# Four result regions with accumulating scatters, and TensorE in the last sum

## The chip, the cores and the metric

The kernel runs on one core of one Trainium2 chip. The metric is the device time of one execution in microseconds (us). Before the change it is 475.52 us, the median of three runs that lie between 475.23 and 477.07 us.

## The reference, cut to what matters

Two layers, each of the form `x = x + s * silu(f)`, work on 1024 tokens of 256 numbers. In the second layer `s` is an attention and `f` is a mixture of experts with 64 experts and a shared expert. Each token goes to its six best experts. The part that matters here is how the experts' rows come back to their tokens:

```python
topk_w, topk_idx = jax.lax.top_k(scores, TOP_K)          # TOP_K = 6
...
buf = jnp.zeros((E, C, D)).at[se, pos_c].add(x[st])      # E = 64 experts, C = 192 slots, D = 256
g = jnp.einsum('ecd,efd->ecf', buf, w_gate)
u = jnp.einsum('ecd,efd->ecf', buf, w_up)
eo = jnp.einsum('ecf,edf->ecd', jax.nn.silu(g) * u, w_down)
gathered = eo[se, pos_c] * weight
y = jnp.zeros_like(x).at[st].add(gathered)               # six rows are added into each token
return y + shared_swiglu(hidden_states)
...
x = x + s * silu(y_and_shared)
```

## The kernel before

The first half of the kernel (layer 0, the attention of layer 1, the routing, the shared expert) is not touched but for a constant and the size of a zero fill. Each token's row is sent to six slots in `slots`, a buffer in HBM with 192 slots per expert, by indirect scatters (line 499). A row carries, beside its 256 numbers, its weight and a number that says where the result goes: `k * 1024 + token - 65536`, made by the `iota` in line 463.

Then 32 pairs of experts follow. A loop of eight turns does four pairs in each turn (`UNROLL = 4`, so pair `q + u` in a turn, u from 0 to 3). For one pair:

- SP loads the weights into a ring of four places and the slots' rows into four buffers. Loads of pair n+4 are issued as soon as pair n has left their place (lines 419 to 427).
- TensorE computes gate and up (line 885), transposes the next pair's rows (line 797) and computes down (lines 903, 904). ScalarE takes the SiLU (line 667), VectorE multiplies (lines 1218, 1221).
- ScalarE weighs the result of each expert into `ye` (line 678).
- VectorE copies each row's destination into `target` and its weight into `weight` (lines 1196, 1198). It does so for the next pair, between two pairs of its products, and before it writes there it waits until the pair four back has landed (`s_added`, line 1193).
- GpSimd (POOL) scatters the rows (`put`, lines 506 to 519): one indirect DMA of up to 128 rows for an expert with no more than 128 rows, two DMAs for an expert with more. Slots that hold no row have a destination out of bounds and are left out. Each row of 1 KB is written to its own place of `parts`, 6 regions (one per k) of 1024 rows in HBM, set to zero at the start.
- POOL then waits for landings (`landed`, lines 521 to 534): for both experts of a pair it loads the expert's number of rows, waits for its DMA's semaphore, and then raises `s_added`. In a turn it does `put(0)`, `put(1)`, `put(2)`, `landed(0)`, `put(3)`, `landed(1)`, `landed(2)`, `landed(3)`.

All of POOL's instructions stand in one queue, and its register loads and branches take their time there as well. ScalarE waits for `s_added` before it overwrites a `ye` that was scattered four pairs earlier (line 675).

After the last pair, SP waits until all is landed (line 431) and loads `parts` in eight DMAs, one for each tile of 128 tokens, 768 KB each (line 434). VectorE adds for each tile the regions 3 to 5 onto 0 to 2 in one instruction (line 1246), then for each quarter (two tiles) adds three regions to the shared expert's result (line 1248). ScalarE takes the SiLU (line 690), VectorE multiplies it by the attention's result (line 1237), POOL adds it to x (line 550; in the last quarter VectorE does, line 1240), and SP stores the quarter (line 440).

Of the kernel before, what the change touches and what calls it, by code (L numbers as in the profile page):

```python
# [15 lines left out]
P = 128  # L16
F32 = mybir.dt.float32
# [39 lines left out]
TURNS = PAIRS // UNROLL  # L57
QUARTERS = 4
FAR = 65536.0
STRUCK = -2.0  # L60
# [10 lines left out]
def program(nc, x_d, wqkv_d, wout_d, lut_d, gidx_d, uidx_d, didx_d, wq_d, wk_d, wv_d, wo_d,  # L71
            gate_d, wgu_d, wda_d, wdc_d, shg_d, shu_d, shd_d, out_d, stage=2):
    ctx = ExitStack()
    with ctx:
# [75 lines left out]
        rdc = [ring[:, u, 1920:2176] for u in range(UNROLL)]  # L150
        parts = R[:, 0:NT * TOPK * D].rearrange("p (t k d) -> p t k d", t=NT, k=TOPK)
        zeros = sb("zeros", [P, 2 * ROW])
# [114 lines left out]
        s_gate1 = sem("s_gate1")  # L267
        s_mul = sem("s_mul")
        s_res = sem("s_res")
        s_res_last = sem("s_res_last")  # L270
        s_out = sem("s_out")
# [41 lines left out]
        slots = nc.dram_tensor("slots", (E * CAP, ROW), F32, kind="Internal").ap()  # L313
        parts_d = nc.dram_tensor("parts", (TOPK * N, D), F32, kind="Internal").ap()

        slots_p = slots.rearrange("(q e s) r -> q e s r", e=2, s=CAP)
        parts_t = parts_d.rearrange("(k t p) d -> p t k d", p=P, k=TOPK)
        SCAT = NT * TOPK
# [39 lines left out]
        def _(sp):  # L358
# [10 lines left out]
            if stage == 0:  # L369
# [8 lines left out]
                         zeros[:].unsqueeze(1).broadcast_to((P, RP // 2, 2 * ROW))).then_inc(s_fill, 16)  # L378
            PR = TOPK * N // P
            sp.dma_start(parts_d.rearrange("(p a b) r -> p a (b r)", p=P, b=2),  # L380
# [54 lines left out]
            for i in range(QUARTERS):  # L435
                if i < QUARTERS - 1:
                    sp.wait_ge(s_res, i + 1)
                else:
                    sp.wait_ge(s_res_last, 1)
                sp.dma_start(out_t[:, quarter[i]], x_sb[:, quarter[i]]).then_inc(s_out, 16)  # L440
# [3 lines left out]
        def _(pool):  # L444
# [9 lines left out]
            if stage:  # L454
# [7 lines left out]
                          allow_small_or_imprecise_dtypes=True)  # L462
                pool.iota(token[:], pattern=[[P, NT], [N, TOPK]], base=-int(FAR), channel_multiplier=1,
                          allow_small_or_imprecise_dtypes=True).then_inc(s_cst1, 1)
# [41 lines left out]
            def put(e, pair, u):  # L506

                def rows_of(first, rest):
                    pool.wait_ge(s_ya, 2 * pair + (e + 3))
                    for j, m, s in ((0, first, s_add[u][e]), (1, rest, s_more[u][e])):  # L510
                        if m:
                            pool.sem_inc(s_go)
                            pool.indirect_dma_start(  # L513
                                out=parts_d, in_=ye[0:m, u, e, j],
                                out_offset=bass.IndirectOffsetOnAxis(ap=target[0:m, u, e, j:j + 1], axis=0),
                                in_offset=None, bounds_check=TOPK * N - 1, oob_is_err=False
                            ).then_inc(s, 16)

                by_size(pool, full_number(pool, pair, e) > 0, rows_of)
# [16 lines left out]
            def body(q, turn, last):  # L536
                for u in range(UNROLL):
                    for e in range(2):
                        put(e, q + u, u)
                    if u >= 2:  # L540
                        landed(q + (u - 2), u - 2, turn + 1)
                for u in (UNROLL - 2, UNROLL - 1):
                    landed(q + u, u, turn + 1)

            pool.sem_inc(s_added, 4)
            turns(pool, body)
            for i in range(QUARTERS - 1):
                ts = slice(2 * i, 2 * i + 2)
                pool.wait_ge(s_mul, i + 1)
                pool.tensor_tensor(x_sb[:, ts], x_sb[:, ts], parts[:, ts, 0], ALU.add).then_inc(s_res, 1)  # L550

# [141 lines left out]
        def _(pe):  # L693
# [216 lines left out]
            turns(pe, body)  # L910

        @block.vector
        def _(dve):
# [267 lines left out]
            def take_slots(u, uses, n, added, full):  # L1181
                b = u % 2
                for e in (1, 0):
                    def take(first, rest):
# [9 lines left out]
                        for j, m in ((0, first), (1, rest)):  # L1194
                            if m:
                                dve.tensor_scalar(target[0:m, u, e, j:j + 1], xe[0:m, u, e, j, D:D + 1], FAR, None,
                                                  ALU.add)
# [36 lines left out]
            def finish(i):  # L1234
                ts = quarter[i]
                dve.wait_ge(s_gate1, i + 1)
                dve.tensor_tensor(parts[:, ts, 0], shared[:, ts], mixed[:, ts], ALU.mult).then_inc(s_mul, 1)
                if i == QUARTERS - 1:
                    dve.wait_ge(s_mul, QUARTERS)
                    dve.tensor_tensor(x_sb[:, ts], x_sb[:, ts], parts[:, ts, 0], ALU.add).then_inc(s_res_last, 1)  # L1240

            half_k = TOPK // 2
            for i, ts in enumerate(quarter):
                for t in range(2 * i, 2 * i + 2):
                    dve.wait_ge(s_part[t], 16)
                    link(dve.tensor_tensor(parts[:, t, 0:half_k], parts[:, t, 0:half_k], parts[:, t, half_k:TOPK], ALU.add))  # L1246
                for k in range(half_k):
                    ins = dve.tensor_tensor(shared[:, ts], shared[:, ts], parts[:, ts, k], ALU.add)  # L1248
                    if k < half_k - 1:
                        link(ins)  # L1250
                ins.then_inc(s_fin, 1)
                if i > 0:
                    finish(i - 1)
            finish(QUARTERS - 1)


# [32 lines left out]
```

## Time and profile before

| what | value |
|---|---|
| median of three runs | 475.52 us |
| the profiled execution: its own time | 477.7 us |
| its span, from the first to the last instruction | 475.9 us |
| TensorE (PE) busy | 402.4 us, 85% of the span |
| VectorE (DVE) busy | 272.7 us, 57% |
| GpSimd (POOL) busy | 208.1 us, 44% |
| ScalarE (ACT) busy | 146.9 us, 31% |
| mean granted TensorE clock | 0.945 |

The profiled execution takes 2.2 us more than the median of the runs, of which 1.8 us lie outside its span. Times in the rows count from the start of the span. A wait or a register instruction of an engine's sequencer does not count as busy; in the chain of waits the sequencers appear as POOLq or SPq.

### The profile page before, as it was taken

The page shows a single profiled execution, that of the slowest core. Times are in us where ns is not written, and L with a number is a line of the kernel's source. Part 1 is how long each engine was busy: PE and PEld are TensorE (multiplying, and loading weights), DVE is VectorE, ACT ScalarE, POOL GpSimd, SP SyncE. Part 2 cuts the span into 40 slices and gives each one's busy share as a digit, 9 for nine tenths or more (in the row PEclk, how much of TensorE's full clock was granted, in tenths as well). Part 3 has the DMA queues.
Part 4 walks back from the last instruction along what each step waited for, and adds up shares of the span by engine and source line. Part 5 has one row for each costly group of instructions (what it writes and reads, how often), then busy time and mean ns, then how long its engine had stood idle before and what let it go on. Part 6 is the DMA issues. An engine that isn't in the chain of part 4 may idle for free.

```text
span 475.9 us, 8942 instructions
## 1 busy us (share of the span) xinstructions
PE 402.4 (85%) x1974; PEld 284.3 (60%) x1975; DVE 272.7 (57%) x687; ACT 146.9 (31%) x295; POOL 208.1 (44%) x216
## 2 busy tenths in 40 slices
PE   0999985999899989699979999999999999994000
PEld 0544332433477546347868988998889888983000
DVE  4999999999896798812113333333323333330395
ACT  1870011111104664410213433443444333432010
POOL 8999930002540217777703434343443444434031
PEclk9999999799999999899989999999999999998555
DMA  7999999000301002322235997899789977801881
GB/s 256 349 331 337 351 405 284 10 0 1 121 0 45 17 11 94 108 97 83 88 107 169 270 281 241 283 320 281 260 253 299 270 234 252 261 18 47 269 282 66
DMA packets 51548, 88.65 MB, mean 186 GB/s; under 512 B 6604, under 2 KB 30916, under 8 KB 51520
## 3 DMA queue, kind: packets, MB, share of 16 engines
q1 hardware_dynamic: 45520, 76.78, 51.3%
q0 software_dynamic: 5856, 11.54, 7.1%
q8 instruction: 12, 0.20, 0.2%
q14 instruction: 16, 0.13, 0.1%
q10 hardware_dynamic: 144, 0.01, 0.0%
HBM read 56.75 MB, written 35.73 MB: 194 GB/s over the span
## 4 chain that ended last, share of the span: by engine, by line
PE 52%; DVE 24%; POOL 9%; issue 8%; DMA 4%; POOLq 1%; ACT 1%; SPq 0%; DVEq 0%; ACTq 0%
PE ps L885 20%; DVE W L983 10%; POOL slots L499 8%; PE ps L903 8%; PE ps L904 7%; PE ps L734 5%; PE ps L758 5%; PE ps L797 4%; DVE R L982 3%; DMA R<-parts 2%; PE ps L768 1%; DVE R L1246 1%; DVE A L1248 1%; DVE R L962 1%; DMA x_sb<-in_x 1%
## 5 line engine op out<-in xcount | busy, mean ns | idle before, releaser
L513 POOL DMA_INDIRECT parts<-H,target x79 | 76.0, 962 | 122.3 <-ACT H L678 82.9
L885 PE MATMUL ps<-A,ring 128*112 128x128 f32 (+3 forms) x768 | 102.1, 290 | 1.5 <-issue 1.4
L885 PEld LDWEIGHTS ps<-A,ring 128*112 128x112 f32 (+1 forms) x768 | 97.3, 184 | 8.2 <-issue 6.9
L1218 DVE TENSOR_TENSOR H<-ps,L 64x128 f32<-64x128 f32 (+1 forms) x64 | 19.8, 309 | 116.1 <-ACT L L667 115.8
L499 POOL DMA_INDIRECT slots<-R,addr_u x48 | 48.0, 999 | 32.1 <-issue 32.1
L477 POOL TENSOR_SCALAR R<-ident_b,lut_p 128x128 bf16<-128x128 bf16 x48 | 55.8, 1181 | 0.1
L983 DVE SCALAR_TENSOR_TENSOR W<-R,lut,W 128x1024 f32<-128x1024 bf16 (+1 forms) x45 | 53.7, 1193 | 0.0
L678 ACT ACTIVATE H<-ps,weight 128x256 f32<-128x256 f32 (+1 forms) x79 | 35.7, 471 | 55.1 <-PE ps L904 54.3
L734 PE MATMUL ps<-xT,W 128*128 128x512 f32 (+1 forms) x96 | 45.3, 629 | 8.4 <-DVE H L951 6.8
L903 PE MATMUL ps<-ring,L 112*128 112x256 f32 (+1 forms) x158 | 48.6, 389 | 0.3 <-DVE L L1221 0.3
L904 PE MATMUL ps<-ring,H 128*128 128x256 f32 (+1 forms) x158 | 47.1, 379 | 0.0
L667 ACT ACTIVATE L<-ps 112x256 f32<-112x256 f32 (+1 forms) x64 | 26.1, 409 | 50.9 <-PE ps L885 49.7
L734 PEld LDWEIGHTS ps<-xT,W 128*128 128x128 f32 (+1 forms) x96 | 17.8, 190 | 35.6 <-issue 33.6
L722 PE MATMUL ps<-R 128*128 128x512 bf16 x144 | 32.5, 380 | 1.4 <-DVE R L962 1.2
L904 PEld LDWEIGHTS ps<-ring,H 128*128 128x128 f32 (+1 forms) x158 | 28.4, 180 | 5.9
L483 POOL TENSOR_TENSOR A<-A 128x512 f32<-128x512 f32 x4 | 5.4, 1339 | 58.3 <-DVE A L999 58.3
L903 PEld LDWEIGHTS ps<-ring,L 112*128 112x128 f32 (+1 forms) x158 | 24.2, 179 | 9.1 <-issue 6.5
L722 PEld LDWEIGHTS ps<-R 128*128 128x128 bf16 x144 | 13.5, 98 | 20.5 <-DVE R L962 5.0
L837 PE MATMUL ps<-xT,W 128*128 128x512 f32 (+1 forms) x48 | 22.4, 629 | 3.9 <-ACT L L638 3.9
L758 PE MATMUL ps<-W,H 128*128 128x256 f32 (+1 forms) x96 | 23.9, 395 | 1.4 <-DVE H L951 1.4
L797 PE MATMUL ps<-ident,A 128*128 128x128 f32 x158 | 22.6, 273 | 1.5 <-DMA A<-slots 1.5
L1187 DVE COPY A<-ps 128x256 f32<-128x256 f32 (+1 forms) x32 | 14.9, 466 | 13.0 <-PE ps L797 12.4
(156 smaller groups left out, 518.6 us busy)
## 6 DMA issues: line engine op xcount, KB each, us to landing
ring<-in_wgu SPq DMA_DIRECT2D x32, 704.0 KB, 4.6
slots<-zeros SPq DMA_DIRECT2D x1, 12384.0 KB, 47.3
A<-slots SPq DMA_DIRECT2D x64, 129.0 KB, 3.1
ring<-in_wda SPq DMA_DIRECT2D x32, 224.0 KB, 4.8
parts<-zeros SPq DMA_DIRECT2D x1, 6144.0 KB, 60.5
R<-parts SPq DMA_DIRECT2D x8, 768.0 KB, 10.1
ring<-in_wdc SPq DMA_DIRECT2D x32, 128.0 KB, 5.3
parts<-H,target POOLq DMA_INDIRECT x79, 4.9
```

The costliest lines, as they stand in the source:

```text
L477: ins = pool.tensor_scalar(diag[:, k, i], ident_b[:], lut_p[:, i, k:k + 1], None, ALU.mult)
L499: pool.indirect_dma_start(out=slots, out_offset=bass.IndirectOffsetOnAxis(ap=addr_u[:, n:n + 1], axis=0), in_=rows[:, t, k], in_offset=Non ...
L513: pool.indirect_dma_start(out=parts_d, in_=ye[0:m, u, e, j], out_offset=bass.IndirectOffsetOnAxis(ap=target[0:m, u, e, j:j + 1], axis=0), ...
L678: ins = act.activation(ye[0:m, u, e, j], ps[0:m, 6 + e, j * D:(j + 1) * D], ACT.Copy, scale=weight[0:m, u, e, j:j + 1])
L722: mm = pe.matmul(ps[:, n], diag[:, k, i], dmask[:, k % 3, n * 512:(n + 1) * 512], start=k == 0 and i == 0, stop=k == LUT - 1 and i == PIEC ...
L734: mm = pe.matmul(ps[0:m, 2 * (j % 2) + g], wgu0[:, g, c, f * P:f * P + m], xT[:, c, half[hf]], start=c == 0, stop=c == DC - 1)
L758: mm = pe.matmul(ps[:, 4 + t // 2, t % 2 * D:(t % 2 + 1) * D], h0[0:m, f, t * P:(t + 1) * P], wd0[0:m, f], start=f == 0, stop=f == FT - 1)
L797: mm = pe.transpose(ps[:, e, lo:lo + P], xe[:, u, e, j, c * P:(c + 1) * P], ident[:])
L885: mm = pe.matmul(out, rgu[u][:, e, c, lo:lo + m], xeT[:, b, e, c, 0:n], start=c == 0, stop=c == DC - 1)
L903: pe.matmul(out, ha[0:FA, b, e, slot], rda[u][0:FA, e], start=True, stop=False)
L904: mm = pe.matmul(out, hc[:, b, e, slot], rdc[u], start=False, stop=True)
L983: ins = dve.scalar_tensor_tensor(acc, mask(k), lut[:, k:k + 1], acc, ALU.mult, ALU.add)
```

## The change

There are four regions instead of six. The region of a row no longer hangs on k: it is the pair's parity and the expert's place in the pair, `u % 2 * 2 + e`. The destination is so the token's number plus 1024 times the region, and the scatter adds to what stands there instead of overwriting it. Two pairs of the same parity write to the same regions, and so `put(u + 1)` comes after `landed(u - 1)`: the order in a turn is now `put(0)`, `put(1)`, `landed(0)`, `put(2)`, `landed(1)`, `put(3)`, `landed(2)`, `landed(3)`. At the end SP loads four regions per tile, 512 KB. TensorE adds the shared expert's result and two of the regions with the identity as weights into PSUM, VectorE adds the two other regions to each other and then both sums, and VectorE alone does the multiplication and the addition to x.

```diff
+REGIONS = 4
+BY_PE = REGIONS - 2
...
-        parts_d = nc.dram_tensor("parts", (TOPK * N, D), F32, kind="Internal").ap()
+        parts_d = nc.dram_tensor("parts", (REGIONS * N, D), F32, kind="Internal").ap()
...
-            PR = TOPK * N // P
+            PR = REGIONS * N // P
...
-                pool.iota(token[:], pattern=[[P, NT], [N, TOPK]], base=-int(FAR), channel_multiplier=1,
+                pool.iota(token[:], pattern=[[P, NT], [0, TOPK]], base=-int(FAR), channel_multiplier=1,
...
-                                in_offset=None, bounds_check=TOPK * N - 1, oob_is_err=False
+                                in_offset=None, bounds_check=REGIONS * N - 1, oob_is_err=False,
+                                compute_op=ALU.add
                             ).then_inc(s, 16)
...
                     for e in range(2):
                         put(e, q + u, u)
-                    if u >= 2:
-                        landed(q + (u - 2), u - 2, turn + 1)
-                for u in (UNROLL - 2, UNROLL - 1):
-                    landed(q + u, u, turn + 1)
+                    if u >= 1:
+                        landed(q + (u - 1), u - 1, turn + 1)
+                landed(q + (UNROLL - 1), UNROLL - 1, turn + 1)
...
-            for i in range(QUARTERS - 1):
-                ts = slice(2 * i, 2 * i + 2)
-                pool.wait_ge(s_mul, i + 1)
-                pool.tensor_tensor(x_sb[:, ts], x_sb[:, ts], parts[:, ts, 0], ALU.add).then_inc(s_res, 1)
...
+            for t in range(NT):
+                pe.wait_ge(s_part[t], 16)
+                for n, v in enumerate([shared[:, t]] + [parts[:, t, k] for k in range(BY_PE)]):
+                    mm = pe.matmul(ps[:, t // 2, t % 2 * D:(t % 2 + 1) * D], ident[:], v, start=n == 0, stop=n == BY_PE)
+                mm.then_inc(s_sum, 1)
...
-                                dve.tensor_scalar(target[0:m, u, e, j:j + 1], xe[0:m, u, e, j, D:D + 1], FAR, None,
+                                dve.tensor_scalar(target[0:m, u, e, j:j + 1], xe[0:m, u, e, j, D:D + 1],
+                                                  FAR + (u % 2 * 2 + e) * N, None,
                                                   ALU.add)
...
                 dve.wait_ge(s_gate1, i + 1)
-                dve.tensor_tensor(parts[:, ts, 0], shared[:, ts], mixed[:, ts], ALU.mult).then_inc(s_mul, 1)
-                if i == QUARTERS - 1:
-                    dve.wait_ge(s_mul, QUARTERS)
-                    dve.tensor_tensor(x_sb[:, ts], x_sb[:, ts], parts[:, ts, 0], ALU.add).then_inc(s_res_last, 1)
-
-            half_k = TOPK // 2
+                link(dve.tensor_tensor(parts[:, ts, 0], shared[:, ts], mixed[:, ts], ALU.mult))
+                dve.tensor_tensor(x_sb[:, ts], x_sb[:, ts], parts[:, ts, 0], ALU.add).then_inc(s_res, 1)
+
             for i, ts in enumerate(quarter):
                 for t in range(2 * i, 2 * i + 2):
                     dve.wait_ge(s_part[t], 16)
-                    link(dve.tensor_tensor(parts[:, t, 0:half_k], parts[:, t, 0:half_k], parts[:, t, half_k:TOPK], ALU.add))
-                for k in range(half_k):
-                    ins = dve.tensor_tensor(shared[:, ts], shared[:, ts], parts[:, ts, k], ALU.add)
-                    if k < half_k - 1:
-                        link(ins)
-                ins.then_inc(s_fin, 1)
+                link(dve.tensor_tensor(parts[:, ts, BY_PE], parts[:, ts, BY_PE], parts[:, ts, BY_PE + 1], ALU.add))
                 if i > 0:
                     finish(i - 1)
+                dve.wait_ge(s_sum, 2 * (i + 1))
+                dve.tensor_tensor(shared[:, ts], ps[:, i].rearrange("p (t d) -> p t d", t=2), parts[:, ts, BY_PE],
+                                  ALU.add).then_inc(s_fin, 1)
             finish(QUARTERS - 1)
```

## Rows read from the trace of the kernel before

**Rows 1.** The page, part 1: busy us (share of the span) and instructions.

```profile
PE 402.4 (85%) x1974; PEld 284.3 (60%) x1975; DVE 272.7 (57%) x687; ACT 146.9 (31%) x295; POOL 208.1 (44%) x216
```

**Rows 2.** Busy time by stretch, six turns: us, PE, PEld, DVE, ACT, POOL, clock, DMA share, GB/s.

```profile
281.60:420.30 138.70, 138.15 (x932) 122.85 (x931) 48.69 (x244) 55.35 (x131) 56.73 (x59) 1.00 0.85 261
```

**Rows 3.** Timeline of POOL's scatters: start us, us, what, idle before and releaser.

```profile
273.55 0.97 POOL L513 DMA_INDIRECT parts<-H,target  x1 [0.55 <-issue]
281.61 0.97 POOL L513 DMA_INDIRECT parts<-H,target  x1 [7.09 <-issue]
...
350.24 0.97 POOL L513 DMA_INDIRECT parts<-H,target  x1 [6.57 <-issue]
351.65 0.97 POOL L513 DMA_INDIRECT parts<-H,target  x1 [0.43 <-issue]
352.92 0.91 POOL L513 DMA_INDIRECT parts<-H,target  x1 [0.30 <-issue]
...
412.85 0.97 POOL L513 DMA_INDIRECT parts<-H,target  x1 [0.51 <-issue]
420.35 0.97 POOL L513 DMA_INDIRECT parts<-H,target  x1 [6.53 <-ACT H L678]
...
435.68 0.97 POOL L513 DMA_INDIRECT parts<-H,target  x1 [0.35 <-issue]
```

**Rows 4.** The chain of waits behind the last scatter: start us, us, what.

```profile
435.46 0.30 POOLq L338
...
436.27 0.29 POOLq L338
...
440.47 0.29 POOLq L338
...
441.33 0.39 SPq L434
```

**Rows 5.** Line 513 by itself: duration ns and time from issue to landing.

```profile
L513 POOL DMA_INDIRECT parts<-H,target x79: 912/972/981, 254.0 to 435.7; - x79
...
DMA to landing us min/median/max: 2.3/4.9/6.3
```

**Rows 6.** Waits from 262 to 434 us: us in total, times, longest.

```profile
DVE H L1218 <- ACT L L667: 107.1, 55, 5.7
...
DVE target L1196 <- POOLq L534: 3.8, 7, 1.0
```

**Rows 7.** The chain of waits at the end, loads of the regions.

```profile
442.94 9.83 DMA R<-parts
```

**Rows 8.** Timeline of the end, all engines.

```profile
446.01 0.96 DVE L1246 TENSOR_TENSOR R<-R 128x768 f32<-128x768 f32 x1 [13.74 <-DMA R<-parts]
...
465.02 2.14 DVE L1248 TENSOR_TENSOR A<-A,R 128x512 f32<-128x512 f32 x3
467.08 2.57 DVE L1237 TENSOR_TENSOR R<-A 128x512 f32<-128x512 f32 x2
467.19 0.63 ACT L690 ACTIVATE A<-A 128x512 f32<-128x512 f32 x1 [4.95 <-DVE A L1248]
...
469.68 0.69 DVE L1240 TENSOR_TENSOR x_sb<-x_sb,R 128x512 f32<-128x512 f32 x1
```

**Rows 9.** Busy time by stretch, columns as in Rows 2: TensorE's clock.

```profile
246.50:249.80 3.30, 3.30 (x15) 3.27 (x14) 0.58 (x2) 0.38 (x1) 0.00 (x0) 0.50 0.46 119
249.90:254.00 4.10, 4.10 (x25) 3.32 (x23) 1.72 (x9) 1.34 (x3) 0.03 (x1) 1.00 0.36 91
...
437.60:475.90 38.30, 0.00 (x0) 0.00 (x0) 21.87 (x25) 2.52 (x4) 5.07 (x3) 0.50 0.60 192
```

**Rows 10.** The chain of waits, one matmul of 256 columns.

```profile
427.39 0.43 PE ps L904 x2
```

**Rows 11.** The page, part 3: queue, packets, MB, share of 16 engines.

```profile
q0 software_dynamic: 5856, 11.54, 7.1%
```

**Rows 12.** The page, part 6: issues, KB each, us to landing.

```profile
parts<-zeros SPq DMA_DIRECT2D x1, 6144.0 KB, 60.5
```

More of the change, by code:

```diff
@@ L150, in program @@
         rdc = [ring[:, u, 1920:2176] for u in range(UNROLL)]
-        parts = R[:, 0:NT * TOPK * D].rearrange("p (t k d) -> p t k d", t=NT, k=TOPK)
+        parts = R[:, 0:NT * REGIONS * D].rearrange("p (t k d) -> p t k d", t=NT, k=REGIONS)
         zeros = sb("zeros", [P, 2 * ROW])
@@ L267, in program @@
         s_gate1 = sem("s_gate1")
-        s_mul = sem("s_mul")
+        s_sum = sem("s_sum")
         s_res = sem("s_res")
-        s_res_last = sem("s_res_last")
         s_out = sem("s_out")
@@ L313, in program @@
         slots = nc.dram_tensor("slots", (E * CAP, ROW), F32, kind="Internal").ap()
-        parts_d = nc.dram_tensor("parts", (TOPK * N, D), F32, kind="Internal").ap()
+        parts_d = nc.dram_tensor("parts", (REGIONS * N, D), F32, kind="Internal").ap()
         slots_p = slots.rearrange("(q e s) r -> q e s r", e=2, s=CAP)
-        parts_t = parts_d.rearrange("(k t p) d -> p t k d", p=P, k=TOPK)
+        parts_t = parts_d.rearrange("(k t p) d -> p t k d", p=P, k=REGIONS)
         SCAT = NT * TOPK
@@ L435, in _ @@
             for i in range(QUARTERS):
[L436 to L439, printed above, removed]
+                sp.wait_ge(s_res, i + 1)
                 sp.dma_start(out_t[:, quarter[i]], x_sb[:, quarter[i]]).then_inc(s_out, 16)
```

## The prediction

> **What bounds the kernel now.** I read the busy times first: TensorE is busy for 85% of the span, no other engine above 60% [rows 1]. Busy time by stretch says where: in six turns of the expert loop, 281.6 to 420.3 us, it is busy for 138.15 of 138.70 us, at full clock, while the DMA engines are busy for 0.85 of the time [rows 2]. So in the loop TensorE is the bound, 138.7 / 6 = 23.1 us a turn. After it, from about 433 us, TensorE does nothing; the end belongs to landings, loads and VectorE.
>
> POOL's share of 44% hides how close it is. Its scatters come in trains: the first of a turn stands at 281.61 and 420.35 us, the last of the turn before it at 273.55 and 412.85, so 8.1 and 7.5 us pass there (seven times; the other five lie between 7.4 and 8.1) [rows 3]. Inside a train they start 1.3 us apart for one expert and 1.4 to 1.5 us apart between experts (350.24, 351.65, 352.92) [rows 3]. Between the trains POOL isn't waiting for data alone: behind the last scatter at 435.68 the chain shows six register loads from 435.46 or 436.27 to 440.47, one for each expert's check, 0.81 us apart at the start and (440.47 - 435.46) / 5 = 1.0 on the mean; I take 0.9 for a check and 1.8 for a pair [rows 4]. POOL's time for a turn before: 59 scatters in six turns [rows 2] are 9.8 a turn, 8.8 intervals of 1.42 us = 12.5; one `landed` before `put(3)`, 1.8; turn's end 7.5; together 21.8 us of the 23.1 that TensorE takes. Its spare time is 1.3 us a turn. That VectorE waited seven times for POOL's `s_added`, 3.8 us in all, says the same; VectorE itself sits idle 107 us for ScalarE, which hides those waits [rows 6].
>
> **The change, part by part.**
>
> *The order of POOL's queue.* No `landed` is added or taken away, but two now stand ahead of `put(3)` and two behind it, instead of one and three. Queued behind a waiting `landed` are the next pair's scatters, and behind these the `s_added` on which VectorE's `target` copies (and so its products and TensorE's down) and ScalarE's weighing depend, four pairs on. With L the time from a scatter's start to its landing:
> - in the turn, two `landed`: 3.6 us;
> - `landed(0)` is now reached 2 intervals and its own two checks behind the last scatter of `put(0)`, 2 x 1.42 + 1.8 = 4.6 us; it waits max(0, L - 4.6);
> - `landed(1)`, one whole `put` and `landed` later, waits for nothing more;
> - at the turn's end POOL reaches the last check some 3 us behind the last scatter, earlier than it lands, so the end is L plus what stands behind it (loop branch, register load, issue): 7.5 less three `landed` at 1.8 is about 2.1, and I take 2.3.
>
> The turn takes POOL 12.5 + 3.6 + 2.3 + L + max(0, L - 4.6) = 18.4 + L + max(0, L - 4.6). Above 23.1 it is the bound, for the buffers are only four pairs deep, and six turns count (the first starts on its own, the last is paid at the end).
>
> *The scatter that adds.* No row shows one, so L has bounds. The plain scatter lands 4.9 us after its issue (median; 2.3 where nothing else moves, 6.3 at most) [rows 5]. One that also reads its place can't land before one that only writes the same rows, so 4.9 is the low end, and 6 x (18.4 + 4.9 + 0.3 - 23.1) = 3 us the loss. The high end is the slowest one with a whole quiet one added for the read, 6.3 + 2.3 = 8.6: 6 x (18.4 + 8.6 + 4.0 - 23.1) = 47 us. I take the median with one more way to HBM and back: of the 2.3 us of a quiet scatter 0.97 is the instruction [rows 5], the other 1.3 the way of the data, and 4.9 + 1.3 = 6.2. That is 18.4 + 6.2 + 1.6 = 26.2 us a turn, 3.1 too many, 6 x 3.1 = 18.6 us. This is the nearest to the medians of the rows and not to their extremes.
>
> The DMA engines get about 6 MB more to read over some 170 us, 37 GB/s on 261 at a share of 0.85 [rows 2]: about 0.97. Weights are loaded three pairs ahead, so I price that at nothing beyond L.
>
> *The landing of the last pair.* Before, SP starts 441.33 - 435.68 = 5.65 us behind the last scatter, six checks [rows 3, 4]. Now four checks are left, some 4 us, and the last scatter lands with nothing else moving, in 2.3 + 1.3 = 3.6 us at most by the above. Gain 1.6 us (bounds: 1.9 less work, or nothing if the landing took 5.6).
>
> *The loads.* The first tile's landing starts VectorE at 446.01, 4.7 us behind the issue; the fourth lands at 442.94 + 9.83 = 452.77, so a tile of 768 KB takes (452.77 - 446.01) / 3 = 2.25 us [rows 7, 8]. Two thirds of the bytes take 1.5; the first lands at 3.9 us, the eighth at 3.9 + 7 x 1.5 = 14.4.
>
> *The sum on TensorE.* A matmul of 256 columns in f32 takes 0.43 us at full clock [rows 10]; 24 of them 10.3 us, at 1.2 GHz 20.6. The granted clock is 0.50 from 437.6 to the end, after TensorE had stopped at 433.5; in the loop's first pair it was 0.50 from 246.5 to 249.8 and 1.00 behind that, with TensorE busy all the time [rows 9]. So I let the first 4 us of its work go at the lower level: tile 0 is done at 6.5 us from the issue, tile 1 at 8.3, then 1.3 us a tile: the last at 16.2. If the clock never rose it would be 3.9 + 20.6 = 24.5.
>
> *VectorE.* For a quarter it has the sum of two regions, the sum with PSUM, the product and the addition to x: four of about 0.69 [rows 8], 2.8 us, under the 3.0 that two tiles take to land. POOL's addition, which it shared with VectorE, is gone. Behind TensorE's last matmul follow sum 0.7, SiLU 0.7, product and addition 1.5, so the end is at 19.2 us from the first issue. Before it is 469.68 + 0.69 - 441.33 = 29.0 [rows 4, 8]. Gain 9.8 us; with the clock low throughout 1.5.
>
> *Nothing:* the zero fill shrinks from 6 MB, which land 60.5 us after issue [rows 12] and are wanted only when the experts' rows come; `iota` and `target` keep their instructions.
>
> **Sum.** 18.6 - 1.6 - 9.8 = +7.2 us. On the profiled execution's 477.7 us this is 484.9, on the median, 2.2 below, 475.5 + 7.2 = 482.7, say 483 us.
>
> **Rivals.**
>
> *The landing stays near its old time (faster).* The doubled data alone is cheap: queue q0 took 7.1% of 16 engines' span, 33.8 us, for 79 + 48 scatters, 0.27 us each [rows 11]. If the read costs only that, L = 5.2: a turn of 24.2, 6 x 1.1 = 6.6, less 11.4: -4.8, 470.7 us; at L = 4.9 it is 3 - 11.4 = -8.4, 467.1. It decides from L = 5.6 down, where the loss of the turns meets the gain of 11.4. For it: the queue's small share. Against it: the loop's loads more than double a scatter's landing already (2.3 to 4.9). Chance 0.35. By the Trainium skill, "Collectives: The Full Stack", section "The bandwidth ceiling: the fold count and why AG ≠ RS ≠ AR", a reducing transfer is slow because it needs two source reads, and not for the addition; by that rule the time is that of L = 5.2, and no row here shows an adding transfer.
>
> *POOL's instruction grows.* It is 0.97 us for 128 rows [rows 5] and could be longer with two addresses to read. 0.3 us more in each interval is 8.8 x 0.3 x 6 = 16 us; with L = 4.9, 16 + 3 - 11.4 = +7.5, 483 us. For it: POOL has 1.3 us to spare in a turn. Against it: the rows are the same 128. Chance 0.06.
>
> *TensorE stays at 1.2 GHz at the end.* The gain falls by 8.3, 491 us with the main case. Against it: at that clock a tile needs 2.6 us and they land every 1.5, so it would have no rest. Chance 0.03.
>
> **How the numbers follow.** The main case, L from 5.9 to 7.2 in the loop, has 0.42; its own range is 479 to 495 us (6 x 2.5 - 11.4 and 6 x 5.1 - 11.4 above the median). L above that, to 8.6 and 511 us, has 0.05; with POOL's instruction and the clock that is 0.56 for slower. The first rival is all of faster, 0.35; L around 5.6, no change, has the 0.09 left. About 0.5%, 2.4 us, is what a measurement tells from no change. The range goes from 465 (the whole gain, no loss in the turns) to 500.
>
> **What would show it.** Scatters' time from issue to landing at 6 us or more in the loop, turns of POOL near 26 us, TensorE idle behind VectorE's products, and VectorE's waits for `s_added` in place of those for ScalarE, would show the main case. TensorE busy throughout the loop, a last scatter near 436 us and an end some 11 us earlier would show the first rival. An interval above 1.5 us inside a train shows the second. The end's steps are right if tiles land 1.5 us apart, and the clock is back at 1.00 within the sum.

## The result and the profile after

The changed kernel takes 487.91 us (median of four runs, 485.45 to 489.85) against 475.54 us before (475.23 to 477.07, four runs): a ratio of 1.0251, 95% interval 1.0198 to 1.0304. It is slower by 12.4 us. The profiled execution of after took 489.85 us, its span 488.1 us; before it was 477.7 and 475.9.

Page of after, parts 1, 3 and 4 (busy us and share; queue, packets, MB, share of 16 engines; the chain that ended last, by engine and by line):

```profile
PE 421.0 (86%) x2022; PEld 297.6 (61%) x2023; DVE 262.4 (54%) x678; ACT 147.2 (30%) x295; POOL 247.5 (51%) x213
...
q0 software_dynamic: 12720, 11.55, 12.5%
...
PE 44%; DMA 16%; DVE 15%; issue 12%; POOLq 8%; POOL 2%; ACT 1%; SPq 1%; DVEq 0%; ACTq 0%
DMA parts<-H,target 13%; POOLq L339 6%; DVE W L983 6%; PE ps L879 5%; PE ps L752 5%; PE ps L831 5%; PE ps L716 4%; PE ps L707 4%; PE ps L728 4%; PE ps L897 2%; PE ps L898 2%; PE ps L852 2%; DMA R<-parts 2%; POOL parts L511 2%; PE ps L808 2%
```

POOL is busy for 39.4 us more than in [rows 1], and the scatters' queue uses 12.5% instead of the 7.1% of [rows 11]: 12720 packets instead of 5856, for the same 11.5 MB. Landings of scatters are now 13% of the chain that sets the end, and POOL's register loads (line 339) another 6%.

The scatters themselves, line 511 of after by itself, as in [rows 5]:

```profile
L511 POOL DMA_INDIRECT parts<-H,target x79: 1418/1547/1595, 251.5 to 461.1; - x79
...
DMA to landing us min/median/max: 3.2/5.5/8.1
```

The instruction grew from 972 to 1547 ns, the median from issue to landing from 4.9 to 5.5 us (on the mean of the loop from 4.9 to 5.9), the longest from 6.3 to 8.1. The traces hold a landing for only some of the 79 scatters, 23 in before and 24 here.

POOL's timeline in after, as in [rows 3]; the first two lines each open a turn, with the wait of the turn's end before them, and the next two lie inside a train:

```profile
281.29 1.54 POOL L511 DMA_INDIRECT parts<-H,target  x1 [7.60 <-ACT H L672]
...
310.96 1.55 POOL L511 DMA_INDIRECT parts<-H,target  x1 [8.30 <-issue]
312.81 1.55 POOL L511 DMA_INDIRECT parts<-H,target  x1 [0.30 <-issue]
314.67 1.55 POOL L511 DMA_INDIRECT parts<-H,target  x1 [0.30 <-issue]
316.53 1.54 POOL L511 DMA_INDIRECT parts<-H,target  x1 [0.30 <-issue]
322.74 1.54 POOL L511 DMA_INDIRECT parts<-H,target  x1 [4.67 <-issue]
...
444.11 1.55 POOL L511 DMA_INDIRECT parts<-H,target  x1 [4.59 <-issue]
...
461.10 1.55 POOL L511 DMA_INDIRECT parts<-H,target  x1 [0.30 <-issue]
```

Scatters follow each other every 1.85 us (before 1.4 to 1.5), and the six turns last 444.11 - 281.29 = 162.8 us, 27.1 a turn, where [rows 2] had 138.7 and 23.1. The last scatter stands at 461.10 instead of 435.68.

Who pays: busy time by stretch in after, columns as in [rows 2], the six turns and one stretch inside them; then waits of after from 250 to 462 us (total, times, longest):

```profile
281.30:444.10 162.80, 145.16 (x941) 128.71 (x940) 50.27 (x240) 55.67 (x132) 89.88 (x59) 0.95 0.84 220
319.50:329.60 10.10, 5.53 (x18) 4.78 (x19) 2.36 (x13) 0.95 (x3) 4.71 (x4) 0.50 0.40 72
```

```profile
DVE target L1196 <- POOLq L533: 35.8, 14, 8.9
...
PE ps L897 <- DVE L L1222: 17.4, 3, 7.4
```

VectorE waits 35.8 us for `s_added` (3.8 in [rows 6]), and TensorE waits three times for VectorE's product, 17.4 us in all. In the six turns TensorE is idle for 162.8 - 145.2 = 17.6 us and busy for 145.2, 7.0 more than in [rows 2]. Part of that is the clock: behind a wait of 7.4 us it runs at 0.50, 1.2 GHz, until 329.6 us. The path of that wait, in the chain of after from 300 to 330 us (start us, us, what):

```profile
301.23 7.18 DMA parts<-H,target
...
312.81 7.99 DMA parts<-H,target
...
320.96 0.07 DVE target L1196
...
323.73 0.30 DVE L L1222
...
324.07 1.22 PE ps L897 x2
```

A turn's last scatter lands after 7.2 us, POOL goes on to the next train, whose second scatter takes 8.0 us to land; only then does `landed(0)` raise `s_added`, VectorE copies `target` (it had waited 8.94 us), makes the next product, and TensorE goes on.

The end in after, timeline of all engines (the last line is the end of VectorE's work):

```profile
464.81 8.40 SPq L435 DMA_DIRECT2D R<-parts  x8
468.66 1.22 PE L909 MATMUL ps<-A,ident 128*128 128x256 f32 x2 [15.29 <-DMA R<-parts]
...
479.79 1.03 PE L909 MATMUL ps<-R,ident 128*128 128x256 f32 x4
...
481.18 1.03 PE L909 MATMUL ps<-R,ident 128*128 128x256 f32 x4
...
484.85 0.69 DVE L1239 TENSOR_TENSOR x_sb<-x_sb,R 128x512 f32<-128x512 f32 x1
```

From the first load to the end of VectorE's work it is 485.54 - 464.81 = 20.7 us, before 470.37 - 441.33 = 29.0 [rows 4, 8].

### The profile page after: what moved, and what is told of

It is laid out like the page before. It is cut to its first block, busy times and chain, and to the rows that moved or that the text cites. A ratio compares the mean times of both kernels' runs of the same rounds, so it can differ in the third digit from the quotient of the medians.

```text
span 488.1 us, 9030 instructions
## 1 busy us (share of the span) xinstructions
PE 421.0 (86%) x2022; PEld 297.6 (61%) x2023; DVE 262.4 (54%) x678; ACT 147.2 (30%) x295; POOL 247.5 (51%) x213
## 3 DMA queue, kind: packets, MB, share of 16 engines
q0 software_dynamic: 12720, 11.55, 12.5%
HBM read 54.66 MB, written 33.64 MB: 181 GB/s over the span
## 4 chain that ended last, share of the span: by engine, by line
PE 44%; DMA 16%; DVE 15%; issue 12%; POOLq 8%; POOL 2%; ACT 1%; SPq 1%; DVEq 0%; ACTq 0%
DMA parts<-H,target 13%; POOLq L339 6%; DVE W L983 6%; PE ps L879 5%; PE ps L752 5%; PE ps L831 5%; PE ps L716 4%; PE ps L707 4%; PE ps L728 4%; PE ps L897 2%; PE ps L898 2%; PE ps L852 2%; DMA R<-parts 2%; POOL parts L511 2%; PE ps L808 2%
## 5 line engine op out<-in xcount | busy, mean ns | idle before, releaser
L511 POOL DMA_INDIRECT parts<-H,target x79 | 120.5, 1525 | 104.9 <-issue 69.1
L1219 DVE TENSOR_TENSOR H<-ps,L 64x128 f32<-64x128 f32 (+1 forms) x64 | 19.8, 309 | 103.7 <-ACT L L661 95.3
L897 PE MATMUL ps<-ring,L 112*128 112x256 f32 (+1 forms) x158 | 50.7, 403 | 17.4 <-DVE L L1222 17.4
L898 PE MATMUL ps<-ring,H 128*128 128x256 f32 (+1 forms) x158 | 49.0, 391 | 0.0
L897 PEld LDWEIGHTS ps<-ring,L 112*128 112x128 f32 (+1 forms) x158 | 25.2, 186 | 26.7 <-issue 13.3
L898 PEld LDWEIGHTS ps<-ring,H 128*128 128x128 f32 (+1 forms) x158 | 29.6, 187 | 6.4
L1196 DVE TENSOR_SCALAR target<-A 128x1 uint32<-128x1 f32 (+1 forms) x79 | 11.1, 147 | 37.1 <-POOLq L533 35.8
```

The lines of the kernel that those rows point to most:

```text
L511: pool.indirect_dma_start(out=parts_d, in_=ye[0:m, u, e, j], out_offset=bass.IndirectOffsetOnAxis(ap=target[0:m, u, e, j:j + 1], axis=0), ...
L897: pe.matmul(out, ha[0:FA, b, e, slot], rda[u][0:FA, e], start=True, stop=False)
L898: mm = pe.matmul(out, hc[:, b, e, slot], rdc[u], start=False, stop=True)
```

## The experiments

The theory joins the prediction's main case and its rival on POOL's instruction: the adding scatter holds POOL up, by its own length and by its later landing, which POOL awaits at the turn's end. The rivals: that the new order of `landed` is to blame and not the addition; that the instruction's length alone is; that the landing alone is.

### Plain scatters in the changed kernel

```diff
-                                in_offset=None, bounds_check=REGIONS * N - 1, oob_is_err=False,
-                                compute_op=ALU.add
+                                in_offset=None, bounds_check=REGIONS * N - 1, oob_is_err=False
```

> The changed kernel with the plain scatter in place of the adding one, four regions, the new order and the new end; what is left out are the additions into a region, the last row written stays. Theory A (the adding scatter's instruction, 1.55 us instead of 0.97, fills POOL's queue): the intervals go back to 1.3 to 1.5 us, a turn to some 23.6 us, and only the gains at the end are left: 475.5 + 3 for the order - 1.9 (landing) - 8.3 (loads and sums) - 2.9 (what follows the last store) = 465 us. Theory B (the new order of waits is what costs): turns stay near 27 us and the time above 480.

Measured: 464.5 us (463.71 to 467.72), ratio 0.9793 [0.9747, 0.9838]. Busy time by stretch, six turns:

```profile
279.70:419.30 139.60, 139.33 (x941) 124.43 (x940) 47.38 (x238) 56.20 (x133) 56.79 (x60) 1.00 0.83 258
```

TensorE is the bound again, at full clock. So the addition in the scatter costs 487.9 - 464.5 = 23.4 us with this order, and everything else in the change gains 475.5 - 464.5, about 11 us, near the forecast's 11.4 for the end, though made up of other parts (see the table below). Set beside after's 162.80 and 145.16, the 23.2 us of the six turns are 17.4 us more idle time and 5.8 us of slower work. Line 511 of this kernel by itself:

```profile
L511 POOL DMA_INDIRECT parts<-H,target x79: 913/974/983, 251.5 to 435.1; - x79
...
DMA to landing us min/median/max: 2.0/3.8/5.8
```

In the new order a plain scatter lands after 3.8 us on the median, not after the 4.9 of before; the traces don't show why. Set beside it, after's 5.5 is 1.7 us later.

### The new order alone, in the kernel before

```diff
-                    if u >= 2:
-                        landed(q + (u - 2), u - 2, turn + 1)
-                for u in (UNROLL - 2, UNROLL - 1):
-                    landed(q + u, u, turn + 1)
+                    if u >= 1:
+                        landed(q + (u - 1), u - 1, turn + 1)
+                landed(q + (UNROLL - 1), UNROLL - 1, turn + 1)
```

> The kernel before with the new order of landed alone, six regions, plain scatters, old end. Theory A: the turn is 12.5 + 3.6 + 2.3 + 4.9 + 0.3 = 23.6 us, 0.5 too many, 6 x 0.5 = 3 us lost, 1.9 won behind the last scatter: 476.6 us. Theory B: turns of 26 us or more, 490 us.

Measured: 480.31 us (476.75 to 480.98, eight runs), ratio 1.0072 [1.0039, 1.0105]. Between the two expectations, nearer to the first. In the profiled execution one late landing reached TensorE, and its next work went at half the clock (granted 0.50 from 365.1 to 368.4 us); the line is from TensorE's timeline:

```profile
365.10 1.22 PE L902 MATMUL ps<-ring,L 112*128 112x256 f32 x2 [3.41 <-DVE L L1220]
```

The order leaves POOL with so little to spare that one landing can reach TensorE. It is worth 1 to 6 us, not 23.

### The addition alone, in the kernel before

```diff
-                                in_offset=None, bounds_check=TOPK * N - 1, oob_is_err=False
+                                in_offset=None, bounds_check=TOPK * N - 1, oob_is_err=False,
+                                compute_op=ALU.add
```

> The kernel before with adding scatters alone: six regions, each row still added to its own zeroed place, old order, old end. Theory A: intervals of 1.85 us, turn 8.8 x 1.85 + 1.8 + 8.1 (6.0 landing + 2.1) = 26.2 us, 3.1 too many, 6 x 3.1 = 18.6: 494 us. Theory C (only the later landing counts, the longer instruction is hidden): 12.5 + 1.8 + 8.1 = 22.4 us, under TensorE's 23.1: 476 us.

Measured: 478.08, 485.13, 485.55 and 489.61 us, so wide a spread that no interval is given. The profile is of the second. Line 513 by itself, and six turns:

```profile
L513 POOL DMA_INDIRECT parts<-H,target x79: 1418/1547/1595, 253.4 to 446.6; - x79
```

```profile
282.50:430.10 147.60, 140.48 (x933) 124.81 (x932) 48.83 (x238) 55.07 (x132) 89.90 (x59) 0.98 0.91 243
```

The longer instruction comes with the addition, whatever the regions are. It costs 3 to 14 us with the old order; all four runs lie between the two expectations (476 and 494).

### Carrying the last pair's landing into the next turn

The check of the turn's last pair goes behind the first `put` of the next turn; the first turn, which has no pair before it, now stands ahead of the loop.

```diff
                     if u >= 1:
                         landed(q + (u - 1), u - 1, turn + 1)
-                landed(q + (UNROLL - 1), UNROLL - 1, turn + 1)
+                    elif not first:
+                        landed(q - 1, UNROLL - 1, turn)
...
-            turns(pool, body)
+            body(0, 0, False, True)
+            with pool.Fori(1, TURNS - 1) as i:
+                body(i * UNROLL, i, False)
+            body((TURNS - 1) * UNROLL, TURNS - 1, True)
+            landed(PAIRS - 1, UNROLL - 1, TURNS)
```

> The changed kernel with only the turn's last landing awaited behind the first put of the next turn; register loads as before. If the landing at the turn's end is what binds, TensorE is the bound again and the time is 463 to 467 us. If POOL's queue time binds, a turn is 9.8 x 1.85 + 4 x 1.8 + 1 = 26.3 us, 3.2 too many, and the time is about 481 us.

Measured: 464.43 us (462.86 to 465.25), ratio 0.9748 [0.9713, 0.9783]. Six turns, then line 511 on the page's part 5 (busy us, mean ns | idle before it, releaser of most), its landings, and VectorE's wait for `s_added` from 262 to 436 us (total, times, longest):

```profile
275.80:417.40 141.60, 141.28 (x959) 126.19 (x958) 49.84 (x249) 56.61 (x134) 89.94 (x60) 1.00 0.98 264
```

```profile
L511 POOL DMA_INDIRECT parts<-H,target x79 | 120.5, 1526 | 79.6 <-ACT H L677 41.2
```

```profile
DMA to landing us min/median/max: 2.6/6.1/7.6
```

```profile
DVE target L1201 <- POOLq L533: 0.9, 4, 0.3
```

POOL's instructions are as long as in after (89.94 us in the stretch) and the landings that the trace holds, nine, no earlier (median 6.1), yet VectorE's waits for `s_added` are down from 35.8 to 0.9 us, TensorE is the bound at full clock and the loss is gone. A little over half of POOL's idle time is now put down to ScalarE, that is to data, 41.2 of 79.6 us. The wait at the turn's end, in which POOL does nothing, is what makes the adding scatter dear. My rival, that the checks and scatters fill POOL's queue whatever is awaited (481 us), falls.

### Keeping the row numbers in registers

`put` keeps the expert's row number, and `landed` uses it instead of loading it again.

```diff
-                by_size(pool, full_number(pool, pair, e) > 0, rows_of)
+                numbers[u, e] = full_number(pool, pair, e)
+                by_size(pool, numbers[u, e] > 0, rows_of)
...
-                    number = full_number(pool, pair, e)
+                    number = numbers[b, e]
```

> The changed kernel with only the number of rows kept in a register between put and landed; the turn still ends with the landing of its last pair. If POOL's own register loads fill its queue, a turn loses some 3 us and the time falls to about 472 us. If the waits for landings bind, the shorter checks turn into longer waits: 8.8 x 1.85 + 2 x 1.0 + 1.3 (wait in the turn) + 6.0 + 1.9 = 27.5 us a turn, as now, and the time stays at 485 to 489 us. I hold the second for likelier.

Measured: 482.96 us on the median of four runs (479.72 to 487.39); the three shorter ones, up to 485.07, have a ratio of 1.0118 [1.0058, 1.0177]. Six turns of the profiled execution, the longest of these runs:

```profile
280.90:443.00 162.10, 146.74 (x964) 129.45 (x962) 51.18 (x251) 57.05 (x135) 89.88 (x59) 0.97 0.85 223
```

The runs lie 5 to 7 us under after on the median (with or without the longest), between the two expectations and nearer to the second, 485 to 489; the turns are 27.0 us in the profiled execution. Eight register loads a turn, up to 7.2 us by the forecast's price of a check, are off the queue and give back at most 1 us a turn. So most of them must have stood beside a running scatter or inside the wait for a landing; that is argued from the sum and not shown one by one.

### Both together

The last two edits in one kernel; the carried check alone loads its number anew.

> The changed kernel, still adding into four regions, with POOL relieved: the expert's number of rows is kept in a register from put to landed instead of being loaded again, and the landing of a turn's last pair is awaited behind the first put of the next turn instead of at the turn's end. Theory A: a turn needs 9.8 x 1.85 = 18.1 us of scatters, and waits of some 1 us a pair, so about 22 to 23 us, and TensorE is the bound again: 475.5 - 1.9 - 8.3 - 2.9 = 462 to 466 us. Theory D (the added reads hold up the loads of weights): TensorE still waits in the loop and the time stays above 478 us.

Measured: 462.85 us (462.31 to 464.35), ratio 0.9745 [0.9711, 0.9779]. Six turns:

```profile
276.00:415.30 139.30, 139.03 (x947) 124.19 (x946) 48.64 (x240) 55.54 (x132) 89.89 (x59) 1.00 0.98 268
```

This is the fastest of all, 12.7 us under the kernel before and 25.1 under the changed one; of these the registers have 1.6 by the medians, though the runs of the two kernels overlap.

### POOL's time without the later landing

Two kernels with plain scatters and the wait at the turn's end, in which POOL sets a spare tile to zero ahead of each expert's scatters: 128 x 256 numbers, then 128 x 640.

```diff
+                    pool.wait_ge(s_spare, 2 * pair + (e + 1))
+                    pool.sem_inc(s_go)
+                    pool.memset(spare[:], 0.0).then_inc(s_spare, 1)
```

> The run with four plain scatters (it leaves out the additions into a region) with a memset of 128x256 on POOL ahead of each expert's scatter: about 0.5 us each, 8 in a turn, 4 us, as much as the adding instruction's 0.43 on 9.8 intervals, while a plain scatter's way to HBM stays as it is. If POOL's time beside the wait at the turn's end is what costs, a turn grows from some 23 to 26 or 27 us and the time from 464.5 to about 484 us. If the later landing of the adding scatters is what costs, 465 to 467 us.

Measured: 471.69 us (470.44 to 477.78, ten runs), ratio 0.9914 [0.9895, 0.9934], between the two expectations. The zeroing's line by itself (ns): 0.32 us, while the intervals between experts grew from 1.45 to 1.50 only to 1.68:

```profile
L511 POOL MEMSET spare<- x64: 311/325/353, 237.4 to 446.5; 128x256 f32 x64
```

> The changed kernel with plain scatters (the additions into a region are left out) and, ahead of each expert's scatters, POOL sets 128 x 640 numbers of a spare tile to zero, some 0.7 us, so that the interval inside a train is about that of the adding scatters, 1.85 us, while each scatter lands as early as a plain one. The wait for the last landing stands at the turn's end. With the smaller tile (128 x 256) the turn was 24.8 us and the time 471.7. If POOL's time is all that the adding scatter costs, the turn is that of the changed kernel, 27.1 us, and the time 485 to 489 us. If the later landing (1.0 us on the mean) has its own part of the loss, the turn is 25.7 to 26.1 us (27.1 less 1.0 to 1.4) and the time 464.5 + 6 x (2.4 to 2.8), 479 to 481 us. If the added time falls into POOL's gaps, as most of the smaller tile's did, it stays at 470 to 474.

Measured: 473.27 us (471.09 to 477.34, twelve runs), ratio 0.9954 [0.9926, 0.9982]. Six turns, then the zeroing and the landings by themselves:

```profile
279.90:428.10 148.20, 143.91 (x957) 128.07 (x956) 49.98 (x242) 56.73 (x135) 87.43 (x107) 0.99 0.78 243
```

```profile
L511 POOL MEMSET spare<- x64: 631/646/668, 237.2 to 444.3; 128x640 f32 x64
...
DMA to landing us min/median/max: 2.1/3.8/5.7
```

POOL is busy for 87.43 us of these six turns, nearly after's 89.88, and the loss against plain scatters is 473.27 - 464.5 = 8.8 us, not 23.4. Twice the zeroing cost 1.6 us more than the first, though the runs of the two overlap. The time is that of the third expectation, by which the added time falls into gaps. So it isn't how long POOL is busy that makes the loss. But the kernel doesn't stand in for the longer instruction in full: the zeroing stands ahead of the scatters, part of it fell into gaps, and the intervals of a train were 1.64 us on the mean, 1.84 in after. With POOL busy nearly as long and the landing at 3.8 us, 14.6 us of the 23.4 don't appear; the 0.2 us missing on 8.8 intervals in six turns would be 10.6 of them, by count. How much of the loss is the instruction's and how much the landing's, this run doesn't decide.

### The end: who adds, and the regions

VectorE alone adds the four regions, in the fastest kernel, and TensorE's loop goes:

```diff
-                link(dve.tensor_tensor(parts[:, ts, BY_PE], parts[:, ts, BY_PE], parts[:, ts, BY_PE + 1], ALU.add))
+                link(dve.tensor_tensor(parts[:, ts, 0:BY_PE], parts[:, ts, 0:BY_PE], parts[:, ts, BY_PE:REGIONS], ALU.add))
...
+                link(dve.tensor_tensor(shared[:, ts], shared[:, ts], parts[:, ts, 0], ALU.add))
+                dve.tensor_tensor(shared[:, ts], shared[:, ts], parts[:, ts, 1], ALU.add).then_inc(s_fin, 1)
```

> The kernel of the run with carry and registers, with VectorE alone adding the four regions and TensorE idle at the end. For a quarter VectorE then has 1.4 + 0.7 + 0.7 for the sums and 1.4 for product and addition, 4.2 us where two tiles land in 3.0: the end comes 4 x 1.2 = 5 us later, 468 us. If the loads bind so far that the way of adding is hidden, 463 to 464 us.

Measured: 467.09 us (465.94 to 469.52), ratio 0.9799 [0.9765, 0.9834]. From the first load to VectorE's end it is 22.9 us, with TensorE 19.8: TensorE's part of the sum is worth 3.1 us there, 4.2 by the medians.

In the kernel before, VectorE adds to x in place of POOL, with nothing else changed:

```diff
-                pool.tensor_tensor(x_sb[:, ts], x_sb[:, ts], parts[:, ts, 0], ALU.add).then_inc(s_res, 1)
...
+                link(dve.tensor_tensor(parts[:, ts, 0], shared[:, ts], mixed[:, ts], ALU.mult))
+                dve.tensor_tensor(x_sb[:, ts], x_sb[:, ts], parts[:, ts, 0], ALU.add).then_inc(s_res, 1)
```

> The kernel before with one edit: VectorE instead of POOL adds to x in the last step of all quarters. If POOL's late addition is what holds the program's end (in the trace before POOL's closing instruction lasts until 475.66 us, 3.1 us behind the last landing of a store), the span ends some 3 us earlier: 472 us, less what VectorE's three more additions of 0.7 us cost. If not, 475 to 477 us.

Measured: 471.14 us (470.99 to 472.71), ratio 0.9891 [0.9864, 0.9918]. The closing drain of POOL (line 74) in before and in this kernel, duration in ns and start:

```profile
L74 POOLq DRAIN  x1: 7853/7853/7853, 467.8 to 467.8; - x1
```

```profile
L74 POOLq DRAIN  x1: 6532/6532/6532, 440.2 to 440.2; - x1
```

In before this drain runs from 467.8 to 475.7, past the last store, and it ends the program. Here it starts at 440.2 and lies beside the loads. Of the 5.0 us between the two profiled spans 3.0 lie behind VectorE's end, 0.8 between the first load and that end, and 1.2 ahead of the first load, where this edit changes nothing. So the drain out of the way, and VectorE's work without POOL beside it, are worth some 3.8 of the 11 us that the new end gains.

Six regions with plain scatters, the carried landing and the new end (TensorE adds the shared result and regions 0 to 2, VectorE the other three):

```diff
-REGIONS = 4
-BY_PE = REGIONS - 2
+REGIONS = 6
+BY_PE = 3
...
-                                in_offset=None, bounds_check=REGIONS * N - 1, oob_is_err=False,
-                                compute_op=ALU.add
+                                in_offset=None, bounds_check=REGIONS * N - 1, oob_is_err=False
```

> Six regions with plain scatters, with the landing of a turn's last pair awaited behind the next turn's first put, and the new end on six regions: TensorE adds the shared result and three regions, VectorE the other three, POOL nothing. The loop is TensorE's. At the end the last of eight tiles of 768 KB lands 20.4 us behind the first issue, then 1.7 + 0.7 + 0.7 + 1.5 us: 25.0 instead of 29.0, and 2.6 behind it instead of 5.5: 475.5 - 1.9 - 4.0 - 2.9 = 467 us. If adding into four regions is worth more than the smaller load, it is 470 us or more; if nothing, 463 to 464.

Measured: 467.69 us (467.59 to 469.18), ratio 0.9848 [0.9829, 0.9867]. With the landing carried over, four added regions are worth 467.7 - 464.4 = 3.3 us at the end against six plain ones; with the registers, 4.8.

## Why it was slower, step by step

The sign was right, and the size was 5 us short: 483 forecast, 487.9 measured, +7.2 against +12.4. Not every step held.

| step | forecast, us | measured, us |
|---|---|---|
| interval of scatters in a train | 1.42, as before | 1.84 on the mean |
| start to landing in the loop, L | 6.2 | 5.9 on the mean |
| POOL's turn | 26.2 | 27.1 |
| last scatter, later by | 18.6 | 25.4 |
| last scatter to first load | -1.6 | 3.71 - 5.65 = -1.9 |
| first load to VectorE's end | -9.8 | 20.7 - 29.0 = -8.3 |
| VectorE's end to the end of the span | 0 | 2.6 - 5.5 = -2.9 |
| sum | +7.2 | +12.3 |

*The turn.* L came out near the forecast, the turn's end with it: 8.3 us, on the mean of the six, lie between a turn's last scatter and the next turn's first, forecast 2.3 + 6.2 = 8.5. That was luck in part. The forecast added 1.3 to the 4.9 of the old order; in the new order a plain scatter lands after 3.8, and the addition makes it 1.7 later, on the medians. The two errors went opposite ways. And the way to the 1.3 was wrong. Of the quiet landing's rise from 2.29 to 3.56 us (the last scatter of each kernel) 0.57 is the longer instruction; I had put all of it on the data and left the instruction as it was. For the data 0.7 is left, or less: in the new order the last of the plain scatters took 2.8 and 2.9 us in two kernels and 2.3 in the two with the zeroing. The step that failed is the term 8.8 x 1.42 = 12.5: at 1.84 it is 16.2, 3.7 us more. The rival on POOL's instruction, given 0.06 and taken as an alternative, was a part of what happened. An error the other way hid most of it. Two `landed` at 1.8 and a wait of 1.6 in the turn were to take 5.2 us; what is left for them is 27.1 - 8.3 - 16.2 = 2.6. The register loads had cover, as the run with the numbers kept in registers suggests.

*From POOL's turn to the time.* The forecast let what POOL's turn takes above 23.1 us count six times, and that held: 27.1 - 23.1 = 4.0, six times 24.1 us where 18.6 was forecast. In TensorE's row nearly the same loss, 23.2 us against plain scatters, has two parts: 17.4 us idle more, and 5.8 us for work at the lower clock behind its waits. The forecast weighed the clock for the end alone. How far the slower work itself lengthened POOL's turn isn't separated. The remaining 25.4 - 24.1 = 1.3 us of the later last scatter lie outside the six turns.

*What the two costs do together.* What is shown is that the adding scatter is dear only behind the wait at the turn's end, in which POOL does nothing: there, with the new order, it costs 23.4 us, and with the landing carried over the long instruction and the late landing cost nothing (464.4). With plain landings and a POOL nearly as busy the loss is 8.8. How the 14.6 us left over divide between the landing and the part of the instruction's time that the zeroing didn't stand for (up to 10.6 by count) remains open; no run had the late landing with the short instruction. That the parts needn't simply add fits a POOL that had 1.3 us to spare in a turn.

*The rule weighed in the prediction.* The Trainium skill, "Collectives: The Full Stack", section "The bandwidth ceiling: the fold count and why AG ≠ RS ≠ AR", puts a reducing transfer's price on its second source read; it says so of the ring's reduce-scatter. This case's counters don't show such a read: the page of after and that of the same kernel with plain scatters both count 54.66 MB read from HBM, and the queue's bytes are unchanged. What rises is the number of packets, from 5856 to 12720, so that a packet of the queue carries 0.91 KB on the mean instead of 1.97. By that rule as I priced it, with 0.3 us from the queue's share, L was 5.2 and the time 470.7; measured, L was 5.9 and the time 487.9, and the quiet landing rose by up to 0.7 us for the data and 0.57 for the instruction. On the instruction, the Trainium skill's "DMA: Bandwidth & Descriptors", section "Anatomy of one DMA — SWDGE (gpsimd) path", calls the making of descriptors a small part of a transfer's fixed cost. Here POOL's instruction grew from 972 to 1547 ns as the queue's packets more than doubled; if that is the making of descriptors, which no run shows, it is not small, and the measurement decides.

*The end.* The first tile started TensorE 3.85 us behind the first load (3.9 forecast), and tiles landed 1.5 us apart, but for one gap of 3.2 between the second and the third, so that the last was there at 15.8 us and not 14.4: that is nearly the whole difference of 1.5 between -9.8 and -8.3. The clock was back at 1.00 by 473.0 us, 4.3 us into TensorE's sum; forecast 4:

```profile
468.70:470.60 1.90, 1.90 (x5) 1.54 (x6) 0.45 (x1) 0.00 (x0) 0.00 (x0) 0.50 0.98 313
...
473.00:482.30 9.30, 9.21 (x39) 6.61 (x37) 7.59 (x12) 1.89 (x3) 0.00 (x0) 1.00 0.80 258
```

What the forecast didn't see is the 2.9 us behind VectorE's end. The chain of before ends with VectorE at 470.37, and the 5.5 us behind it look like the last store; but that lands at 472.6, and what lasts until 475.7 is POOL's drain. The last experiment but one took POOL's additions away, and there the drain lay beside the loads and the span ended 2.5 us behind VectorE, as in after.

*The other rivals.* The landing near its old time needed L below 5.6; it was 5.9, and the instruction's part wasn't in that account. TensorE at 1.2 GHz throughout the sum didn't happen: the line above has it at 1.00 from 473.0 us on.

## What to carry to other kernels

A scatter that adds is not a plain scatter with a later landing: price its instruction on the issuing engine and its landing apart, and multiply the first by all of them. Where an engine issues transfers and also awaits them, ask what it could issue while it waits; moving one wait behind the next independent issue took 23.5 us back here, with neither cost made smaller. And read what stands between the last useful instruction and the end of the span, since an engine used late can end the program with its own closing work.

## What the runs showed of the hardware that was not expected

- The adding form of the indirect scatter holds POOL for 1547 ns instead of 972 on the median (up to 128 rows of 1 KB), in every kernel that has it, with four regions or six.
- POOL's closing drain took 7.9 us in before, the first 1.3 of them beside its last addition, 6.5 in the kernels whose scatters are plain and whose POOL does nothing at the end, and 4.8 in after. In before it set the end of the program; where POOL stopped at its last scatter it lay beside the loads and didn't set the end.
- POOL's additions at the end of before slowed VectorE's beside them: the two instructions at 456.52 take 2.88 us, where one without POOL beside it takes 0.96 (timeline of before):

```profile
452.86 0.96 DVE L1246 TENSOR_TENSOR R<-R 128x768 f32<-128x768 f32 x1 [0.51 <-DMA R<-parts]
...
456.52 2.88 DVE L1246 TENSOR_TENSOR R<-R 128x768 f32<-128x768 f32 x2
456.69 1.90 POOL L550 TENSOR_TENSOR x_sb<-x_sb,R 128x512 f32<-128x512 f32 x1 [20.03 <-DVE R L1237]
```

  The Trainium skill, "GPSIMD Engine Reference", section "1. Specifications", says that the two share their way to SBUF, and that VectorE's instructions with two inputs from there contend. The trace agrees: in the kernel without POOL's additions the same two instructions take 1.94 us.
- A wait of 7.4 us in the loop cost TensorE the clock as well: 0.50 from 319.5 to 329.6 us, 5.5 of which were work, so a stall has a second price.
